# Six PSUM banks for the sums, row halves on GpSimd and earlier loads in a scan and mixture-of-experts kernel

## The chip, the cores and the metric

The kernel runs on one core of one Trainium2 chip. The metric is the time of one execution on the device in microseconds (us), the median of several. The engines are named as in the profile: PE is TensorE, ACT is ScalarE, DVE is VectorE, POOL is GpSimd, SP is SyncE.

## The reference

The input x is 8 x 512 rows of 256 numbers (4,096 rows), fp32.

```python
ah = tanh(a)                          # 256 numbers
y[b, t] = ah * y[b, t-1] + (b_vec * x)[b, t]
x = layernorm(x + y @ w_out.T + b_out)
logits = x @ router_w.T               # 8 experts
top_w, top_i = top_k(softmax(logits), 2); top_w = top_w / sum(top_w)
h = gelu(x @ w1[e], approximate=False)     # 256 -> 1024
x = layernorm(x + sum over the two experts of top_w * (h @ w2[e]))
```

## The kernel before

**Set-up.** ACT issues five loads (lines 614 to 618): a, b and b_out, 256 single elements each, then router_w, then w_out. One semaphore, `small_loaded`, counts all five, and ACT, DVE and PE wait for the whole of it (619, 788, 493). SP meanwhile issues three of the eight x chunks and the first expert's w1 (330 to 332), and later alternates x chunks with expert weights. PE transposes x chunk 0, w_out and router_w, then x chunk 1 (503), and forms small products (L507) that fold the router into the output projection. ACT scales them into `w_aug`.

**Stage 1** loops over eight chunks c of 512 rows, four tiles of 128 each. For a chunk, PE transposes x into two PSUM banks (L471; four banks hold two chunks), ACT copies them to SBUF (`copy_xT`, L592), DVE scans along time from PSUM (`scan`, L740), PE sums projection, residual and logits of each tile into one of four banks named `quad` (`project`, L484 to L489), DVE takes mean and variance (`statistics`, L750, L753), ACT takes the root (`deviation`, L598), DVE makes scale, shift and logits (`scales`, L759 to L762), ACT normalises a tile into `xs` (`normalise`, L606) and stores the chunk (`store_xs`, L611) to `xs_rows` in HBM. The sum of a tile waits until the same tile of the chunk before is normalised (480). All orders are written out by hand. ACT does for each chunk: root and normalise of two tiles, the sum of squares of one expert's w1 (`square`, L583), root and normalise of the other two, `copy_xT` of chunk c+2, store. DVE does: scan (c+1, first half), statistics, scan (second half), scales, statistics, scales, and after every odd chunk `choose` (L770 to L785), the top two experts of eight tiles.

**Routing.** DVE counts the rows of each expert and gives every row of every choice a slot (L812 to L849). Two rounds of one-hot matrices (L859 to L862) for 32 columns each follow, with `weight_scale(0)` and the tables of experts (L819 to L873) between the rounds; PE multiplies them (L533) so that each slot finds its row, and DVE turns the result into indices (L884 to L897) and signals `route_ready`. ACT squares w2 meanwhile and makes the high fp16 half of expert 0's weights (`split_high`, L655); DVE makes the low half (`split_low`, L878). SP copies `xs_rows` to the accumulator `acc_rows` once all chunks are stored.

**Expert stage.** 36 tiles of 256 slots are used. For tile j: POOL gathers fp32 rows (`gather`, L421) into `xgf`; ACT makes their high fp16 half times 2,048 (`xhi`, L675), DVE the low one (`xlo`, L911); SP transposes both with DMA (`transpose_g`, L357); PE multiplies by w1 in three products (`up`, L550 to L552) of 48 matmuls; ACT applies GELU (L682) in quarters; DVE splits the result (`split`, L921, L923); PE multiplies by w2 (`down`, L569 to L571), 48 matmuls; ACT scales by the routing weight (`copy_y`, L691), which POOL has gathered (`gather_w`, L431); POOL adds the rows to `acc_rows` by an indirect DMA (`scatter`, L443). `skewed` (42) writes the software pipeline of each engine out: stage (lag, f) handles tile s - lag in step s, in the order of the list. POOL's list is gather(s), scatter(s-3), gather_w(s-1). PE's is up(s-1), down(s-2). ACT's is xhi(s), gelu(s-1), the high halves of expert s's weights, copy_y(s-2); DVE's is

```python
[(0, xlo), (None, split_lows), (1, split)]
```

so in steps 1 to 7 the low halves of expert s (2 x L878) stand ahead of the split of tile s-1.

**The end.** ACT loads `acc_rows` in eight chunks, DVE, ACT and POOL (L458) normalise them (L939 to L955, L716), and SP stores the output.

## Time and profile before

| | us |
|---|---|
| median of 3 runs | 574.65 (573.78 to 575.06) |
| profiled execution, own time | 572.17 |
| its span | 570.2 |
| PE busy in the span | 463.2 (81%) |
| ACT, DVE, POOL busy | 256.4, 320.1, 302.6 |
| first sum of stage 1 | at 18.48 |
| first expert matmul | at 133.41 |
| load of the accumulator for the last norm | at 540.69 |
| mean granted PE clock | 0.92 of full speed |

The span is what the hardware profiler recorded of one execution; its own time is 2 us longer. PE busy is counted from matmuls whose ends are modelled. Idle time of an engine costs nothing by itself: what counts is which wait ends last.

### The profile page before, as it was taken

The page shows a single profiled execution, that of the slowest core. Times are in us where ns is not written, and L with a number is a line of the kernel's source. Part 1 is how long each engine was busy: PE and PEld are TensorE (multiplying, and loading weights), DVE is VectorE, ACT ScalarE, POOL GpSimd, SP SyncE. Part 2 cuts the span into 40 slices and gives each one's busy share as a digit, 9 for nine tenths or more (in the row PEclk, how much of TensorE's full clock was granted, in tenths as well). Part 3 has the DMA queues.
Part 4 walks back from the last instruction along what each step waited for, and adds up shares of the span by engine and source line. Part 5 has one row for each costly group of instructions (what it writes and reads, how often), then busy time and mean ns, then how long its engine had stood idle before and what let it go on. Part 6 is the DMA issues. An engine that isn't in the chain of part 4 may idle for free.

```text
span 570.2 us, 12481 instructions
## 1 busy us (share of the span) xinstructions
PE 463.2 (81%) x3861; PEld 410.4 (72%) x3862; DVE 320.1 (56%) x680; ACT 256.4 (45%) x412; POOL 302.6 (53%) x250
## 2 busy tenths in 40 slices
PE   2998864335788998999999999999999999999300
PEld 1987763334677777788888888888888888888300
DVE  0465666942778888646446446455356455464073
ACT  1556556933666666244243343343342443333054
POOL 3000020035067888667766777677677677673433
PEclk9998997556989999999999999999999999999855
DMA  8999803814133344435435445344344354351395
GB/s 300 295 331 394 303 37 112 331 22 82 21 66 57 56 64 65 89 58 82 75 64 84 72 69 88 74 70 78 74 68 81 72 81 76 67 92 22 42 377 210
DMA packets 73961, 67.01 MB, mean 118 GB/s; under 512 B 47496, under 2 KB 65424, under 8 KB 73872
## 3 DMA queue, kind: packets, MB, share of 16 engines
q1 hardware_dynamic: 54128, 38.84, 23.2%
q0 software_dynamic: 16128, 18.93, 21.5%
q10 hardware_dynamic: 3680, 8.93, 4.2%
q8 instruction: 14, 0.23, 0.2%
q14 instruction: 11, 0.09, 0.1%
HBM read 39.11 MB, written 22.32 MB: 108 GB/s over the span
## 4 chain that ended last, share of the span: by engine, by line
PE 59%; DVE 13%; ACT 8%; DMA 7%; POOL 6%; issue 5%; SPq 1%; ACTq 1%; POOLq 0%; DVEq 0%
PE bank L550 10%; PE bank L551 9%; PE bank L552 9%; PE quad L569 9%; PE quad L570 9%; PE quad L571 9%; POOL acc_rows L443 3%; ACT wbuf L583 2%; DMA acc_rows<-arena,idx 2%; DVE arena L740 2%; POOL desk L421 2%; ACT wbuf L716 2%; DMA wbuf<-L_attn_w_out 2%; DMA arena<-arena 2%; DVE wbuf L878 2%
## 5 line engine op out<-in xcount | busy, mean ns | idle before, releaser
L550 PE MATMUL bank<-arena,wbuf 128*128 128x256 f16 x576 | 158.9, 276 | 26.1 <-DMA arena<-arena 25.1
L443 POOL DMA_INDIRECT acc_rows<-arena,idx x72 | 127.3, 1768 | 84.7 <-ACT arena L691 66.6
L569 PE MATMUL quad<-wbuf,arena 128*128 x576 | 157.1, 273 | 3.4 <-DVE arena L923 2.4
L551 PE MATMUL bank<-arena,wbuf 128*128 128x256 f16 x576 | 158.7, 275 | 0.0
L552 PE MATMUL bank<-arena,wbuf 128*128 128x256 f16 x576 | 158.6, 275 | 0.0
L570 PE MATMUL quad<-wbuf,arena 128*128 x576 | 157.1, 273 | 0.0
L571 PE MATMUL quad<-wbuf,arena 128*128 x576 | 157.0, 273 | 0.0
L421 POOL DMA_INDIRECT desk<-xs_rows,idx x72 | 76.8, 1066 | 67.8 <-issue 67.8
L682 ACT ACTIVATE arena<-bank,unz 128x512 f32<-128x512 f32 x144 | 93.4, 682 | 42.0 <-PE bank L552 28.6
L923 DVE SCALAR_TENSOR_TENSOR arena<-arena,hs 128x512 f16<-128x512 f32 x144 | 108.6, 754 | 5.1
L911 DVE SCALAR_TENSOR_TENSOR arena<-desk,arena 128x512 f16<-128x512 f32 x36 | 24.8, 689 | 135.8 <-ACT arena L675 135.8
L431 POOL DMA_INDIRECT wsl<-w_rows,idx x72 | 79.1, 1098 | 25.9 <-issue 21.6
L691 ACT ACTIVATE arena<-quad,wsl 128x256 f32<-128x256 f32 x72 | 30.1, 469 | 136.8 <-PE quad L571 136.8
L550 PEld LDWEIGHTS bank<-arena,wbuf 128*128 x576 | 56.9, 99 | 35.7 <-issue 28.6
L921 DVE TENSOR_SCALAR arena<-arena,hs 128x512 f16<-128x512 f32 x144 | 72.6, 504 | 3.9 <-ACT arena L682 3.6
L569 PEld LDWEIGHTS quad<-wbuf,arena 128*128 128x128 f16 x576 | 56.3, 98 | 11.7 <-issue 4.8
L552 PEld LDWEIGHTS bank<-arena,wbuf 128*128 x576 | 57.0, 99 | 7.2
L551 PEld LDWEIGHTS bank<-arena,wbuf 128*128 x576 | 57.0, 99 | 6.9
L570 PEld LDWEIGHTS quad<-wbuf,arena 128*128 128x128 f16 x576 | 56.3, 98 | 6.8
L571 PEld LDWEIGHTS quad<-wbuf,arena 128*128 128x128 f16 x576 | 56.4, 98 | 6.4
L878 DVE SCALAR_TENSOR_TENSOR wbuf<-wbuf,ws 128x2048 f16<-128x2048 f32 x16 | 37.0, 2348 | 22.8 <-ACT wbuf L655 22.8
L675 ACT ACTIVATE arena<-desk 128x512 f16<-128x512 f32 x36 | 22.7, 629 | 57.5 <-DMA desk<-xs_rows,idx 57.5
(145 smaller groups left out, 420.2 us busy)
## 6 DMA issues: line engine op xcount, KB each, us to landing
wbuf<-L_ffn_w SPq DMA_DIRECT2D x16, 1024.0 KB, 10.4
arena<-L_attn_x SPq DMA_DIRECT2D x8, 512.0 KB, 5.7
wbuf<-acc_rows ACTq DMA_DIRECT2D x8, 512.0 KB, 7.3
out<-wbuf SPq DMA_DIRECT2D x8, 512.0 KB, 2.9
xs_rows<-arena ACTq DMA_DIRECT2D x4, 512.0 KB, 4.5
xs_rows<-wbuf ACTq DMA_DIRECT2D x4, 512.0 KB, 4.8
desk<-xs_rows,idx POOLq DMA_INDIRECT x72, 2.8
arena<-arena SPq DMA_TRANSPOSE x72
```

The costliest lines, as they stand in the source:

```text
L421: nc.gpsimd.indirect_dma_start(out=xgf[u][:, q, :], out_offset=None, in_=xs_rows, in_offset=column(0, j, q)).then_inc(xgf_loaded[u], 16)
L431: nc.gpsimd.indirect_dma_start(out=wsl[u][:, q:q + 1], out_offset=None, in_=w_rows, in_offset=column(1, j, q)).then_inc(wsl_loaded[u], 16)
L443: nc.gpsimd.indirect_dma_start(out=acc_rows, out_offset=column(2, j, q), in_=ys[u][:, q, :], in_offset=None, compute_op=ALU.add).then_inc( ...
L550: pe.matmul(o, w_hi, x_hi, start=(dc == 0), stop=False)
L551: pe.matmul(o, w_hi, x_lo, start=False, stop=False)
L552: last = pe.matmul(o, w_lo, x_hi, start=False, stop=(dc == DC - 1))
L569: pe.matmul(o, hh[u][:, hc, c], w_hi, start=(hc == 0), stop=False)
L570: pe.matmul(o, hh[u][:, hc, c], w_lo, start=False, stop=False)
L571: last = pe.matmul(o, hl[u][:, hc, c], w_hi, start=False, stop=(hc == HC - 1))
L682: act.activation(g[:, q, :], bank[q][:, :], ACT.Gelu, scale=unz[:, 0:1]).then_inc(gelu_done, 1)
L921: dve.tensor_scalar(hi, g[:, q, :], hs[:, 0:1], None, ALU.mult).then_inc(hh_done, 1)
L923: dve.scalar_tensor_tensor(out=lo, in0=g[:, q, :], scalar=hs[:, 0:1], in1=hi, op0=ALU.mult, op1=ALU.subtract).then_inc(h_ready, 1)
```

## The change

- w_out and router_w are loaded first, each with a semaphore of its own; the three vectors follow. SP issues two x chunks and waits for w_out before the third.
- x is transposed into two banks in place of four, one chunk ahead, by PE after the first sum of the chunk before. The sums get a ring of six banks (`pool6`), and a tile's sum waits for the tile six before it.
- The rows are normalised times 2,048 (eps and later scales are changed to match). POOL makes their high and low fp16 halves in stage 1 (`halves`), ACT stores them (`store_xh`) to a new array `xh_rows`, and the gather reads that straight into the fp16 tile. `xhi` and `xlo` of the expert stage are gone. The halves lie in the place of the seventh expert's w2, whose load waits for their store.
- ACT's `copy_xT(c+1)` comes at the top of chunk c's work, behind the stores of the chunk before. The exponential comes before the squares of w2, expert 0's high half of w1 after the first of them.
- The one-hots are made in four rounds of 16 columns; `weight_scale(0)` comes ahead of them, the tables behind them; `split_low(0, 0)` comes before the wait for PE's result, `split_low(1, 0)` before the pipeline.
- DVE's pipeline is split(s-1), then the low halves of expert s. ACT's steps are counted one earlier; its order within the expert stage is otherwise kept.

```diff
-        bank = [ctx.enter_context(nc.psum_tensor(f"bank{i}", [P, 512], F32)) for i in range(4)]
-        quad = ctx.enter_context(nc.psum_tensor("quad", [P, 4, 512], F32))
-        bank += [quad[:, i, :] for i in range(4)]
+        bank = [ctx.enter_context(nc.psum_tensor(f"bank{i}", [P, 512], F32)) for i in range(2)]
+        pool6 = ctx.enter_context(nc.psum_tensor("pool6", [P, RB, 512], F32))
+        bank += [pool6[:, i, :] for i in range(RB)]
...
+        xhl = [carve(wbuf[1][:, E - 1, :], last_slot, [FT, 2 * D], F16) for _ in range(HR)]
...
-            for c in range(XR):
-                load_x(c)
+            load_x(0)
+            load_x(1)
+            sp.wait_ge(wo_loaded, 16)
+            load_x(2)
...
-            for e in range(B - XR, E - 1):
+            for e in range(B - XR, E - 2):
                 load_w(1, e, w2_loaded)
+            for r in range(HR):
+                sp.wait_ge(xh_stored[r], 16 * (B // HR))
+            load_w(1, E - 2, w2_loaded)
             for r in range(SR):
                 sp.wait_ge(xs_stored[r], 16 * (B // SR))
             load_w(1, E - 1, w2_loaded)
...
-                apart(sp, xg_ready, j + 1)
+                apart(sp, xg_loaded[u], 32 * (half + 1))
...
+            def halves(c):
+
+                pool.wait_ge(norm_done, FT * (c + 1))
+                if c >= HR:
+                    pool.wait_ge(xh_stored[c % HR], 16 * (c // HR))
+                for h in range(2):
+                    t = slice(2 * h, 2 * h + 2)
+                    last = nc.gpsimd.tensor_copy(xhl[c % HR][:, t, 0:D], xs[c % SR][:, t, :])
+                last.then_inc(hi_done, 1)
+                pool.wait_ge(hi_done, c + 1)
+                for h in range(2):
+                    t = slice(2 * h, 2 * h + 2)
+                    last = nc.gpsimd.tensor_tensor(xhl[c % HR][:, t, D:2 * D], xs[c % SR][:, t, :],
+                                                   xhl[c % HR][:, t, 0:D], ALU.subtract)
+                last.then_inc(lo_done, 1)
+
+            for c in range(B - 1):
+                halves(c)
             pool.wait_ge(xT_done, 2 * B)
             nc.gpsimd.iota(iota_r, pattern=[[1, P], [0, NH]], base=0, channel_multiplier=0, **loose
                            ).then_inc(consts_made, 1)
+            halves(B - 1)
...
-                    pool.wait_ge(xg_ready, j - 1)
+                    pool.wait_ge(xgT_ready[u], 32 * half)
                 for q in range(SUB):
                     nc.gpsimd.indirect_dma_start(
-                        out=xgf[u][:, q, :], out_offset=None, in_=xs_rows, in_offset=column(0, j, q)
-                        ).then_inc(xgf_loaded[u], 16)
+                        out=xg[u][:, q, :], out_offset=None, in_=xh_rows, in_offset=column(0, j, q)
+                        ).then_inc(xg_loaded[u], 16)
...
-                    if c >= 2:
-                        pe.wait_ge(scan_done, 2 * (c - 2) + dc + 1)
+                    if c >= 1:
+                        pe.wait_ge(scan_done, 2 * (c - 1) + dc + 1)
                     for i in range(FT):
-                        last = pe.transpose(bank[2 * u + dc][:, i::FT],
+                        last = pe.transpose(bank[dc][:, i::FT],
...
+                    t = FT * c + i
+                    o = pool6[:, t % RB, 0:DE]
+                    if t >= RB:
+                        pe.wait_ge(norm_done, t - RB + 1)
...
+                    if i == 0 and c + 1 < B:
+                        transpose_x(c + 1)
 
             pe.wait_ge(ident_made, 1)
             transpose_x(0)
...
             last.then_inc(rwT_done, 1)
-            transpose_x(1)
...
-            for h in range(2):
+            for h in range(NPART):
                 pe.wait_ge(onehot_ready, h + 1)
                 for n in range(NH):
                     last = pe.matmul(bank[0][:, 0:NQ], row1h[h][:, :, n], col1h[h][:, :, n],
-                                     start=(h == 0 and n == 0), stop=(h == 1 and n == NH - 1))
+                                     start=(h == 0 and n == 0), stop=(h == NPART - 1 and n == NH - 1))
...
+                    act.wait_ge(lo_done, c - SR + 1)
...
+            def store_xh(c):
+                act.wait_ge(lo_done, c + 1)
+                act.dma_start(xh_c[c], xhl[c % HR]).then_inc(xh_stored[c % HR], 16)
+
+            act.dma_start(wo, w_out.rearrange("(c p) d -> p c d", p=P)).then_inc(wo_loaded, 16)
+            act.dma_start(rw, router_w).then_inc(rw_loaded, 16)
             with nc.allow_non_contiguous_dma(reason="three vectors, one element a partition"):
-                act.dma_start(ab[:, 0, :], a.rearrange("(c p) -> p c", p=P)).then_inc(small_loaded, 16)
-                act.dma_start(ab[:, 1, :], b.rearrange("(c p) -> p c", p=P)).then_inc(small_loaded, 16)
-                act.dma_start(ab[:, 2, :], b_out.rearrange("(c p) -> p c", p=P)).then_inc(small_loaded, 16)
-            act.dma_start(rw, router_w).then_inc(small_loaded, 16)
-            act.dma_start(wo, w_out.rearrange("(c p) d -> p c d", p=P)).then_inc(small_loaded, 16)
-            act.wait_ge(small_loaded, 16 * 5)
+                act.dma_start(ab[:, 0, :], a.rearrange("(c p) -> p c", p=P)).then_inc(vec_loaded, 16)
+                act.dma_start(ab[:, 1, :], b.rearrange("(c p) -> p c", p=P)).then_inc(vec_loaded, 16)
+                act.dma_start(ab[:, 2, :], b_out.rearrange("(c p) -> p c", p=P)).then_inc(vec_loaded, 16)
+            act.wait_ge(vec_loaded, 16 * 3)
...
-            copy_xT(1)
             act.wait_ge(zeros_made, 1)
             act.dma_start(acc_rows[N:N + SL, :].rearrange("(k p) n -> p k n", p=P), zeros).then_inc(dump_ready, 16)
             for c in range(B):
+                if c + 1 < B:
+                    copy_xT(c + 1)
                 deviation(c, 0)
                 normalise(c, 0)
                 if c < B - 1:
                     square(0, c, w1_loaded)
                 deviation(c, 1)
                 normalise(c, 1)
-                if c + 2 < B:
-                    copy_xT(c + 2)
                 store_xs(c)
+                if c >= 1:
+                    store_xh(c - 1)
...
             square(0, E - 1, w1_loaded)
+            act.wait_ge(gap_done, 1)
+            act.activation(gap[:, :], gap[:, :], ACT.Exp, scale=1.0 / XS).then_inc(exp_done, 1)
+            store_xh(B - 1)
             square(1, 0, w2_loaded)
-            act.wait_ge(gap_done, 1)
-            act.activation(gap[:, :], gap[:, :], ACT.Exp).then_inc(exp_done, 1)
-            for e in range(1, E):
-                square(1, e, w2_loaded)
             act.wait_ge(ws_ready, 1)
             act.wait_ge(res_done, NT)
             split_high(0, 0)
+            for e in range(1, E):
+                square(1, e, w2_loaded)
             act.wait_ge(ws_ready, 2)
             act.wait_ge(dump_ready, 16)
             split_high(1, 0)
-
-            def xhi(j, u, half):
-                act.wait_ge(xgf_loaded[u], 32 * (half + 1))
-                if later(j):
-                    apart(act, xgT_ready[u], 32 * half)
-                act.activation(xg[u][:, :, 0:D], xgf[u], ACT.Copy, scale=XS).then_inc(xhi_done, 1)
 
...
-                if s:
-                    for m in range(2):
-                        split_high(m, s)
+                for m in range(2):
+                    split_high(m, s + 1)
 
             act.wait_ge(route_ready, 1)
-            skewed(act, NJ, [(0, xhi), (1, gelu), (None, split_highs), (2, copy_y)], first=E,
+            skewed(act, NJ, [(0, gelu), (None, split_highs), (1, copy_y)], first=E - 1,
                    last=LAST, there=tiles_used(act))
...
+            weight_scale(0)
+            dve.tensor_scalar(unz[:, :], pow2[:, 0:1], 1.0 / (S_TOP * XS), None, ALU.mult)
+            dve.tensor_scalar(hs[:, :], ipow2[:, 0:1], S_TOP / 16, None, ALU.mult)
...
+            dve.wait_ge(lo_done, B)
 
             def over(v, n):
                 return v.unsqueeze(1).to_broadcast([P, n, NH])
 
-            for h in range(2):
+            for h in range(NPART):
                 link(dve.tensor_tensor(col1h[h], iota_r[:, 0:NQ, :], over(slj[:, h * NH:(h + 1) * NH], NQ),
                                        ALU.is_equal))
                 dve.tensor_tensor(col1h[h], col1h[h], over(code[:, h, :], NQ), ALU.mult)
                 dve.tensor_tensor(row1h[h], iota_r, over(slr[:, h * NH:(h + 1) * NH], P), ALU.is_equal
                                   ).then_inc(onehot_ready, 1)
-                if h == 0:
-                    weight_scale(0)
-                    dve.tensor_scalar(unz[:, :], pow2[:, 0:1], 1.0 / (S_TOP * XS), None, ALU.mult)
-                    dve.tensor_scalar(hs[:, :], ipow2[:, 0:1], S_TOP / 16, None, ALU.mult)
-                    link(dve.tensor_tensor(endt[:, :], base[:, :], nt[:, :], ALU.add))
-                    dve.tensor_scalar(used[:, :], endt[0:1, E - 1:E], float(NJ - LAST), None, ALU.max)
-                    link(dve.tensor_tensor(past[:, :, :], iota_j[0:1, :, :],
-                                           endt[0:1, :].unsqueeze(1).to_broadcast([1, NJ, E]), ALU.is_ge))
-                    link(dve.tensor_reduce(expf[:, :], past[:, :, :], AX.X, ALU.add))
-                    dve.tensor_scalar(expert[:, 0:NJ], expf[:, :], float(E - 1), None, ALU.min
-                                      ).then_inc(tables_ready, 1)
+
+            link(dve.tensor_tensor(endt[:, :], base[:, :], nt[:, :], ALU.add))
+            dve.tensor_scalar(used[:, :], endt[0:1, E - 1:E], float(NJ - LAST), None, ALU.max)
+            link(dve.tensor_tensor(past[:, :, :], iota_j[0:1, :, :],
+                                   endt[0:1, :].unsqueeze(1).to_broadcast([1, NJ, E]), ALU.is_ge))
+            link(dve.tensor_reduce(expf[:, :], past[:, :, :], AX.X, ALU.add))
+            dve.tensor_scalar(expert[:, 0:NJ], expf[:, :], float(E - 1), None, ALU.min).then_inc(tables_ready, 1)
...
+            split_low(0, 0)
             dve.wait_ge(place_done, 1)
...
-            split_low(0, 0)
 
             weight_scale(1)
...
-            def xlo(j, u, half):
-                dve.wait_ge(xhi_done, j + 1)
-                dve.scalar_tensor_tensor(out=xg[u][:, :, D:2 * D], in0=xgf[u], scalar=XS, in1=xg[u][:, :, 0:D],
-                                         op0=ALU.mult, op1=ALU.subtract).then_inc(xg_ready, 1)
...
             def split_lows(s):
-                if s == 0:
-                    split_low(1, 0)
-                else:
+                if s:
                     for m in range(2):
                         split_low(m, s)
 
-            skewed(dve, NJ, [(0, xlo), (None, split_lows), (1, split)], first=E, last=LAST, there=tiles_used(dve))
+            split_low(1, 0)
+            skewed(dve, NJ, [(1, split), (None, split_lows)], first=E, last=LAST, there=tiles_used(dve))
```

`weight_scale`, `split`, `up`, `down`, the last norm and the scatters are as before.

## Rows read from the trace of the kernel before

**Rows 1.** Window: us, PE, PEld, DVE, ACT, POOL busy (x), PE clock, DMA share, GB/s.

```profile
300.00:400.00 100.00, 100.00 (x919) 89.46 (x917) 52.18 (x88) 35.95 (x65) 72.25 (x59) 1.00 0.46 76
```

**Rows 2.** Timeline, set-up: start, us, engine, line, op, tiles [idle before].

```profile
13.07 0.20 ACT L620 ACTIVATE th<-ab 128x2 f32<-128x2 f32 x1 [8.36 <-DMA wbuf<-L_attn_w_out]
...
16.21 1.72 PE L507 MATMUL quad<-wbuf 128*128 128x8 f32 x8
...
18.48 1.24 PE L484 MATMUL quad<-wbuf,arena 128*128 128x264 f32 x2 [0.56 <-issue]
```

**Rows 3.** DMA queues from 5 to 7 us: packets, MB, share of 16 engines.

```profile
q10 hardware_dynamic: 297, 0.00, 8.3%
```

**Rows 4.** Timeline of chunks 1 and 2 in stage 1.

```profile
30.04 0.68 ACT L592 ACTIVATE arena<-bank,ab 128x512 f32<-128x512 f32 x1
...
38.91 0.69 ACT L592 ACTIVATE arena<-bank,ab 128x512 f32<-128x512 f32 x1
39.04 0.34 ACTq L611 DMA_DIRECT2D xs_rows<-arena  x1
...
40.89 1.25 DVE L740 TENSOR_TENSOR_SCAN arena<-th,bank 128x512 f32<-128x512 f32 x1
```

**Rows 5.** Chain of waits, last chunk and first gather: start, us, what.

```profile
83.39 1.27 PE quad L484 x2
...
91.23 0.44 DVE stats L750
...
124.99 2.83 DMA desk<-xs_rows,idx
```

**Rows 6.** POOL groups by shape: busy us, mean ns, idle before.

```profile
L458 POOL TENSOR_SCALAR wbuf<-wbuf,mv,rstd 128x256 f32<-128x256 f32 x8 | 9.8, 1222 | 15.4 <-DVE shift L955 15.4
...
L385 POOL COPY wbuf<-ident 128x128 f32<-128x128 f32 x1 | 0.3, 280 | 0.0
```

**Rows 7.** Line 939: ns min/median/max, first and last start.

```profile
L939 DVE BATCH_NORM_STATS2 stats<-wbuf x32: 394/410/429, 543.9 to 559.7; 128x6 f32<-128x256 f32 x32
```

**Rows 8.** Timeline of the routing and the first tile.

```profile
101.52 1.46 DVE L859 TENSOR_TENSOR arena<-arena,slj 128x2496 f16<-128x2496 f16 x1
...
106.59 0.16 DVE L819 TENSOR_REDUCE top<-bank 128x1 f32<-128x8 f32 x1
...
109.28 1.44 DVE L859 TENSOR_TENSOR arena<-arena,slj 128x2496 f16<-128x2496 f16 x1
...
114.47 4.84 PE L533 MATMUL bank<-arena 128*128 128x78 f16 x32 [2.84 <-DVE arena L862]
...
122.53 2.16 POOL L421 DMA_INDIRECT desk<-xs_rows,idx  x1 [46.15 <-issue]
...
129.32 2.62 SPq L357 DMA_TRANSPOSE arena<-arena  x2
...
133.41 0.39 PE L550 MATMUL bank<-arena,wbuf 128*128 128x256 f16 x1 [13.78 <-DMA arena<-arena]
```

**Rows 9.** Timeline of POOL in the expert stage.

```profile
159.18 2.87 POOL L443 DMA_INDIRECT acc_rows<-arena,idx  x1 [16.70 <-ACT arena L691]
...
192.10 0.95 POOL L421 DMA_INDIRECT desk<-xs_rows,idx  x1 [0.30 <-issue]
193.35 2.75 POOL L421 DMA_INDIRECT desk<-xs_rows,idx  x1 [0.30 <-issue]
...
244.63 1.97 POOL L443 DMA_INDIRECT acc_rows<-arena,idx  x1 [3.44 <-ACT arena L691]
```

**Rows 10.** Timeline of DVE beside it.

```profile
192.92 4.62 DVE L878 SCALAR_TENSOR_TENSOR wbuf<-wbuf,ws 128x2048 f16<-128x2048 f32 x2 [2.10 <-ACT wbuf L655]
```

**Rows 11.** Timeline of ACT at the first expert split.

```profile
141.69 3.88 ACT L655 ACTIVATE wbuf<-wbuf,ws 128x2048 f16<-128x2048 f32 x2
```

**Rows 12.** The page's costliest groups: busy us, mean ns, idle before.

```profile
L682 ACT ACTIVATE arena<-bank,unz 128x512 f32<-128x512 f32 x144 | 93.4, 682 | 42.0 <-PE bank L552 28.6
L923 DVE SCALAR_TENSOR_TENSOR arena<-arena,hs 128x512 f16<-128x512 f32 x144 | 108.6, 754 | 5.1
```

More of the change, by code:

```diff
@@ L506, in _ @@
                 for ec in range(DC):
-                    last = pe.matmul(quad[:, 2, dc * E:(dc + 1) * E], wo[:, ec, dc * P:(dc + 1) * P],
+                    last = pe.matmul(pool6[:, 5, dc * E:(dc + 1) * E], wo[:, ec, dc * P:(dc + 1) * P],
                                      rwT[:, ec, :], start=(ec == 0), stop=(ec == DC - 1))
@@ L597, in deviation @@
                 act.wait_ge(mv_done, 2 * c + h + 1)
-                act.activation(std[u][:, t], mv[u][:, t, 1], ACT.Sqrt, bias=eps1[:, 0:1]).then_inc(std_done, 1)
+                act.activation(std[u][:, t], mv[u][:, t, 1], ACT.Sqrt, bias=eps1[:, 0:1], scale=XS ** -2
+                               ).then_inc(std_done, 1)
             def normalise(c, h):
```

93 lines of the change are left out of this document (49 added, 44 removed).

## The prediction

> **What bounds the kernel now.** I read the chain of waits first, then windows of 10 us over the span, then timelines where a window showed TensorE idle. The steady expert stage is bound by TensorE: 919 matmuls in 100 us with no idle time [rows 1], so a tile of 96 matmuls takes 10.45 us, 5.2 for its up half and 5.2 for its down half. Nothing in the change touches that, so all that can be won lies in four stretches before it. The set-up, to 18.48 us, waits for w_out, which lands at 13.07 [rows 2]. Stage 1 runs in a ring through ACT and DVE: ACT copies the transposed x (L592), DVE scans, takes statistics and scales, ACT normalises and squares, and only then copies again; two such copies stand 8.87 us apart, and in the next round DVE's scan starts late at 40.89 because the choosing of experts is ahead of it [rows 4]. The routing goes from 101.52 to the first expert matmul at 133.41 [rows 8]. Last comes a ramp, in which the experts' weights are still being split: POOL's scatters 0 and 7 stand 85.45 us apart, 12.2 us a tile in place of 10.45 [rows 9]. There POOL is held up by DVE: a gather took 2.75 where the one before it took 0.95, and it ended 0.87 us after the first of two splits of 2.3 us each had ended [rows 9, 10].
>
> **Set-up.** The 768 four-byte packets of the three vectors are ahead of w_out in ACT's queue and go at 297 in 2 us beside the saturated queue of SP [rows 3]. With w_out first and SP held after two x loads, they are last and get part of the time alone. At 115 to 150 packets a us from about 5 us on they land between 10.2 and 11.7, in place of 13.07: I take 10.9, a gain of 2.2 (bounds 0.5 and 4, if the gate on SP helps not at all or fully). The tanh, the first copy and all scales wait for them as before. TensorE's small products (L507) no longer queue behind the transposes of chunk 1, which started them at 16.21, about 0.7 after their input: -0.7. Together **-2.9**.
>
> **Two banks for the transposes, six for the sums.** Chunk 1's transposes now follow the first sum of chunk 0, so its copy and scan, which DVE has ahead of chunk 0's statistics, come later: sum 3.0 at the low clock, transposes and copy 1.7, scan 1.2, against 5.6 from the first matmul to the first statistics now. That puts chunk 0 1.7 late, and 0.4 more for its store: **+2.1**, once. Afterwards the transposes are done before ACT wants them, by about 2 us at full clock. ACT's copy now stands behind the store of the rows, which waits for the last normalise, and behind the store of the halves. A store takes 0.34 to issue; now the copy goes ahead of it (38.91 and 39.04) [rows 4]. That is 0.9 more in a round; after odd chunks the choosing covers it (40.89), after 2 and 4 nothing does: **+1.8**. TensorE's sums never stood on this ring but in the last chunk, where all four wait for chunk 6's normalise: 83.39 to 91.23 [rows 5]. With six banks the first two need only the scan, 1.0 earlier: **-1.0**. If the clock stayed high there it would be 2.8.
>
> **Halves on POOL.** Eight times two copies and two subtractions of 128x512. The trace has a copy of 128x128 at 0.28 us and a tensor_scalar of 128x256 at 1.22 [rows 6], so one instruction lies between 1.1 (the copy's rate) and 2.4 or, with two tensor inputs at the slower rate, 4.9. I take 1.1 for a copy and 1.6 for a subtraction, 5.4 a chunk, nearer to the copy's row, since the slow row reads two operands per partition besides. That fits into 8.87, and the last ones end at about 99.5, before the one-hots want them. Their time costs nothing as long as DVE isn't slowed. DVE's statistics beside POOL's tensor_scalar took 394 to 429 ns, all 32 alike [rows 7], so the lower bound is zero; those have one tensor input, and no row shows DVE with two beside a POOL instruction that reads. The upper bound is DVE losing POOL's whole time in the choosing and the routing, 9 us. I take **+2.0**, nearer to the row. The Trainium skill, SBUF — State Buffer, "Who interferes with whom", says that a DVE instruction with two SBUF inputs contends with a GpSimd instruction that reads SBUF, and the second to come blocks fully; by that this term would be 7. By GPSIMD Engine Reference, 3.1, a tensor_tensor of 2,048 elements takes 4,497 ns, an estimate of 1.1 us for ours. The 3.7 MB more that are stored run under a DMA load that ends long before the weights are wanted.
>
> **Routing.** Now the one-hots start at 101.52, are broken by 2.7 us of scale and tables (106.59 to 109.28), the last matmuls run from 114.47 to 119.31 with the indices right behind [rows 8]. After: 1.4 us of scale first, then four quarters, 10.9 together, to 113.8; only the last quarter's 16 matmuls, half of 4.84, stand behind, to 116.2. Tables and the low split of the first expert fill the wait and overrun it, to 117.4: indices 1.9 earlier. POOL's first gather then has no split to wait for, 2.16 becomes about 0.95: 1.2. The copy and the subtraction after landing, 127.82 (124.99 + 2.83) [rows 5] to the transposes at 129.32 [rows 8], are gone: 1.4. Sum **-4.5**. Against it: the halves' store pushes the last two weight loads and the copy to the accumulator back 7 to 9 us, into the first gather; it can cost 0 to 3, I take **+1.0**. ACT's last squares end 1 to 3 us later, under the gather.
>
> **Ramp.** Counted from the first up matmul, U = 133.41. Now DVE splits the next expert before tile 0's hidden rows, so down(0) comes late, scatter 0 waits 16.7 us and starts at U+25.8 [rows 9]. ACT's two high splits take 3.88 [rows 11]; after the change DVE makes tile 0's halves at once, about 1.26 a quarter (0.75 of it L923) behind GELUs of 0.68 [rows 12]. up(0) keeps 7.6 (the last GELU, 0.68, ends at 141.69, where rows 11 begin), up(1) ends at U+13.8, down(0) at 19.0, scatter 0 is at 20.7. Rounds of POOL stay at 12.2, since the splits block it as before. Gather 4 ends at 30.7; landing and transposes take 6.1 (2.83 - 0.95 + 133.41 - 129.2) without the detour through ACT and DVE, so up(4), wanted at 39.9, has 3.1 in hand, up(5) 1.1, and up(6) to up(8) wait 1.0, 1.8 and 1.7. Scatter 7 comes at U+98.4, now U+111.2: -12.8. I give back 1.0 for a clock that may fall in these pauses: **-11.8**. Bounds: 4 (only down(0) earlier, then POOL's pace) and 13. From there to the end nothing changes: tiles at TensorE's pace, and the same last scatters and norm.
>
> **Sum:** -2.9 + 2.1 + 1.8 - 1.0 + 2.0 - 4.5 + 1.0 - 11.8 = -13.3. The profiled execution took 572.17 (span 570.2 and 2 around it), so 558.9. It lies 2.5 under the median of the three runs, 574.65, so the forecast is **561.3**.
>
> **Rivals.** (a) DVE and POOL block each other where both read SBUF. POOL's copies start while DVE still chooses (it holds the scan until 40.89 [rows 4]), and each small two-input instruction can wait for one of POOL: of the two copies' 2.2 I take 1.7 more after chunks 1, 3 and 5, all exposed, and some 2 in the routing, 5 beyond my term: 566.3. For it is that POOL already waits for DVE's splits; against it that no DVE row of before grew. Chance 0.25. (b) The ramp stays at POOL's pace throughout: the gathers are served no sooner, since each comes after a scatter. Then only the earlier down(0) and the missing waits of up(1) to up(2) count, about 4 of 11.8: 569.1. For it: the mean round of 12.2 is POOL's own; against it: two steps that stood in ACT's and DVE's queues behind the splits are gone from each gather's way. Chance 0.18. (c) Slower: POOL's halves become the pace of stage 1. At the tensor_scalar's rate per input (2.44 the copy, 4.9 the subtraction) a chunk takes 14.6, eight from 30.04, the end of chunk 0 [rows 4], end at 147, and the one-hots, which wait for the last, start 44 late: 605. It turns the sign from 10.7 us a chunk, 2.7 an instruction. Against it is the copy's row. Chance 0.04. (d) Nothing comes of it: vectors land as late as before, and collision of gather and copy, port and stores take the rest: 574. Chance 0.05. My forecast has 0.45; 0.03 is left for better than 557.
>
> **Range.** It must take in (a) and (b) and the bounds of set-up and ramp: 556 to 570. About 0.2% is what a measurement can tell from no change, 1.1 us. Faster: 0.45 + 0.25 + 0.18 + 0.03 and a part of (d), 0.92; same 0.03; slower 0.05.
>
> **What would show it.** Tanh at 10.9 and the first sum near 15.6; copies of x every 9.7 us in even rounds and 10.2 in odd; POOL's four instructions under 6 us a chunk, DVE's two-input rows unchanged; indices near 117.5 and the first up matmul 4 us before 133; scatter 0 some 21 us after it; TensorE pauses of 1 to 2 us at up(6) to up(8) and none after. I am wrong if POOL's halves last over 8 us a chunk, if choosing stretches beyond 4 us, or if scatters 0 to 7 with U still span 111 us.

## The result and the profile after

| | before | after |
|---|---|---|
| median, us | 574.21 (570.39 to 575.06, 4 runs) | 564.88 (564.44 to 566.94, 4 runs) |
| profiled execution, its span | 572.17, 570.2 | 564.46, 562.6 |
| mean granted PE clock | 0.923 | 0.915 |

The ratio is 0.9849, with a 95% interval of 0.9815 to 0.9884: 9.3 us faster by the medians, where 13.3 was forecast. The profiled executions, in which the time is followed below, lie 7.7 apart, since that of before took 2.0 less than its median and that of after 0.4 less.

I compare the same places in both traces, in order of time. **Set-up**, timeline of the kernel after (start, us, engine, line, operation, tiles; in brackets the idle time before and what ended it):

```profile
6.93 0.20 ACT L659 ACTIVATE th<-ab 128x2 f32<-128x2 f32 x1 [2.15 <-DMA ab<-L_attn_b_out]
...
11.90 1.24 PE L518 MATMUL pool<-wbuf,arena 128*128 128x264 f32 x2 [0.56 <-issue]
```

and the DMA queues from 5 to 7 us (packets, MB, share of the 16 engines):

```profile
q1 hardware_dynamic: 122, 0.43, 64.4%
q10 hardware_dynamic: 816, 0.00, 22.3%
```

The first sum comes 6.6 earlier than in [rows 2]; the forecast was 2.9. In the same two microseconds 816 packets of the vectors' queue pass, where 297 did [rows 3] with SP's queue at 90.5%. They don't pass evenly: 575 of them go from 5.5 to 6, where SP's queue is at 31.5%, and all have gone by 6.5. So the gate on SP works almost in full, and the tanh comes at 6.93, not at 10.9.

**Stage 1.** The same view after chunk 1, the choosing of experts (DVE) and the halves (POOL) side by side:

```profile
33.52 0.65 DVE L805 MAX8 desk<-desk 128x8 f32<-128x8 f32 x8
...
34.61 1.24 POOL L432 CAST wbuf<-arena 128x512 f16<-128x512 f32 x2 [5.92 <-ACT arena L641]
34.74 0.63 DVE L811 TENSOR_TENSOR desk<-desk,rev 128x64 f32<-128x64 f32 x1
35.40 0.22 DVE L812 TENSOR_REDUCE k<-desk 128x8 f32<-128x64 f32 x1
...
35.93 2.27 POOL L437 TENSOR_TENSOR wbuf<-arena,wbuf 128x512 f16<-128x512 f32 x2
35.96 1.21 DVE L815 SCALAR_TENSOR_TENSOR desk<-desk 128x64 f32<-128x64 f16 x1
37.20 0.22 DVE L817 TENSOR_REDUCE k<-desk 128x8 f32<-128x64 f32 x1
37.45 0.82 DVE L818 TENSOR_TENSOR desk<-rev,k 128x64 f16<-128x64 f32 x1
...
38.45 1.25 DVE L774 TENSOR_TENSOR_SCAN arena<-th,bank 128x512 f32<-128x512 f32 x1
```

Before, the same three instructions stood beside an idle POOL:

```profile
37.99 0.64 DVE L770 MAX8 desk<-desk 128x8 f32<-128x8 f32 x8
...
39.21 0.22 DVE L776 TENSOR_TENSOR desk<-desk,rev 128x64 f32<-128x64 f32 x1
...
39.98 0.22 DVE L780 SCALAR_TENSOR_TENSOR desk<-desk 128x64 f32<-128x64 f16 x1
...
40.49 0.22 DVE L783 TENSOR_TENSOR desk<-rev,k 128x64 f16<-128x64 f32 x1
```

Look at where the long ones end. L815 starts with POOL's first subtraction, 35.93, and ends at 37.17, just behind that one (half of 2.27, over at 37.07); L818 ends at 38.27, just behind the second, over at 38.20. By these rows a DVE instruction with two inputs in SBUF waits for POOL's to finish, while L812 and L817, with one input, keep their 0.22. From the start of the choosing to the next scan 2.9 have become 4.9. The halves themselves are cheap: 3.5 a chunk, against 5.4 in the forecast.

**Routing**, timeline of the kernel after:

```profile
107.57 0.81 DVE L898 TENSOR_TENSOR arena<-arena,slj 128x1248 f16<-128x1248 f16 x1
...
121.98 0.22 DVE L920 TENSOR_SCALAR va<-bank 128x78 int32<-128x78 int32 x1
...
125.16 1.20 POOL L455 DMA_INDIRECT arena<-xh_rows,idx  x1 [24.01 <-issue]
126.62 1.01 SPq L362 DMA_DIRECT2D w_rows<-wab  x2
126.67 0.98 POOL L455 DMA_INDIRECT arena<-xh_rows,idx  x1 [0.30 <-issue]
...
133.19 5.24 SPq L370 DMA_TRANSPOSE arena<-arena  x4
...
138.03 0.39 PE L583 MATMUL bank<-arena,wbuf 128*128 128x256 f16 x1 [16.26 <-DMA arena<-arena]
```

The one-hots start 6.05 later than in [rows 8], though the last normalise (96.06, before 92.79) is only 3.3 later. From them to the indices it takes 14.41, before 17.83. Then comes the surprise: from the issue of the second gather to the first transpose it takes 6.52. Before it was 124.99 to 129.32 [rows 5, 8], 4.33, of which 2.83 was the landing and the rest ACT's copy and DVE's subtraction. So the first expert matmul comes 4.6 later than before. **Ramp**, POOL's timeline after:

```profile
159.14 2.49 POOL L477 DMA_INDIRECT acc_rows<-arena,idx  x1 [13.80 <-ACT arena L726]
...
237.68 1.63 POOL L477 DMA_INDIRECT acc_rows<-arena,idx  x1 [2.06 <-ACT arena L726]
```

Scatters 0 and 7 stand 21.1 and 99.7 behind the first expert matmul, before 25.8 and 111.2 [rows 8, 9]: for scatter 7 that is 11.6 less. Behind them 0.8 more is won, to the load of the accumulator (540.69, after 532.97), and the end is the same.

### The profile page after: what moved, and what is told of

Read it like the earlier page. It is cut to its first block, busy times and chain, and to the rows that moved or that the text cites. A ratio compares the mean times of both kernels' runs of the same rounds, so it can differ in the third digit from the quotient of the medians.

```text
span 562.6 us, 12353 instructions
## 1 busy us (share of the span) xinstructions
PE 463.5 (82%) x3861; PEld 412.7 (73%) x3862; DVE 311.9 (55%) x650; ACT 243.4 (43%) x376; POOL 324.3 (58%) x285
## 4 chain that ended last, share of the span: by engine, by line
PE 62%; DVE 12%; ACT 7%; DMA 7%; issue 5%; POOL 4%; ACTq 1%; SPq 1%; POOLq 0%; DVEq 0%
PE pool L604 10%; PE pool L602 10%; PE pool L603 10%; PE bank L583 5%; PE bank L584 5%; PE bank L585 5%; PE pool L583 5%; PE pool L585 5%; PE pool L584 5%; DMA arena<-xh_rows,idx 2%; ACT wbuf L750 2%; ACT wbuf L616 2%; DVE arena L774 2%; DMA arena<-arena 2%; POOL acc_rows L477 2%
## 5 line engine op out<-in xcount | busy, mean ns | idle before, releaser
L477 POOL DMA_INDIRECT acc_rows<-arena,idx x72 | 120.4, 1672 | 79.6 <-ACT arena L726 60.9
L602 PE MATMUL pool<-wbuf,arena 128*128 x576 | 157.0, 273 | 1.1 <-issue 1.1
L603 PE MATMUL pool<-wbuf,arena 128*128 x576 | 157.0, 273 | 0.0
L604 PE MATMUL pool<-wbuf,arena 128*128 x576 | 157.0, 273 | 0.0
L455 POOL DMA_INDIRECT arena<-xh_rows,idx x72 | 74.0, 1028 | 47.5 <-issue 44.7
L583 PE MATMUL bank<-arena,wbuf 128*128 128x256 f16 x288 | 79.7, 277 | 21.6 <-DMA arena<-arena 20.7
L726 ACT ACTIVATE arena<-pool,wsl 128x256 f32<-128x256 f32 x72 | 30.2, 471 | 145.6 <-PE pool L604 145.6
L584 PE MATMUL bank<-arena,wbuf 128*128 128x256 f16 x288 | 79.7, 277 | 0.0
L585 PE MATMUL bank<-arena,wbuf 128*128 128x256 f16 x288 | 79.6, 276 | 0.0
L583 PE MATMUL pool<-arena,wbuf 128*128 128x256 f16 x288 | 78.5, 273 | 0.0
L584 PE MATMUL pool<-arena,wbuf 128*128 128x256 f16 x288 | 78.5, 273 | 0.0
L585 PE MATMUL pool<-arena,wbuf 128*128 128x256 f16 x288 | 78.5, 273 | 0.0
L717 ACT ACTIVATE arena<-bank,unz 128x512 f32<-128x512 f32 x72 | 49.4, 687 | 53.0 <-PE bank L585 53.0
L717 ACT ACTIVATE arena<-pool,unz 128x512 f32<-128x512 f32 x72 | 49.5, 687 | 43.7 <-PE pool L585 43.0
L602 PEld LDWEIGHTS pool<-wbuf,arena 128*128 128x128 f16 x576 | 56.4, 98 | 8.0 <-issue 1.4
L603 PEld LDWEIGHTS pool<-wbuf,arena 128*128 128x128 f16 x576 | 56.4, 98 | 6.6
L604 PEld LDWEIGHTS pool<-wbuf,arena 128*128 128x128 f16 x576 | 56.4, 98 | 6.5
L583 PEld LDWEIGHTS bank<-arena,wbuf 128*128 x288 | 28.5, 99 | 26.6 <-issue 23.0
```

The lines of the kernel that those rows point to most:

```text
L455: nc.gpsimd.indirect_dma_start(out=xg[u][:, q, :], out_offset=None, in_=xh_rows, in_offset=column(0, j, q)).then_inc(xg_loaded[u], 16)
L477: nc.gpsimd.indirect_dma_start(out=acc_rows, out_offset=column(2, j, q), in_=ys[u][:, q, :], in_offset=None, compute_op=ALU.add).then_inc( ...
L583: pe.matmul(o, w_hi, x_hi, start=(dc == 0), stop=False)
L584: pe.matmul(o, w_hi, x_lo, start=False, stop=False)
L585: last = pe.matmul(o, w_lo, x_hi, start=False, stop=(dc == DC - 1))
L602: pe.matmul(o, hh[u][:, hc, c], w_hi, start=(hc == 0), stop=False)
```

## The experiments

What is called less or more than after compares medians with 564.88. All ratios are against the kernel before, which ran beside each group: its median was 574.04 beside e1 to e4, 573.81 beside e5 to e8 and 572.86 beside e9 to e12. A difference of medians of two groups can so be off by some 1.3, and where it matters the ratios are compared too. U is the start of the first expert matmul.

**e3, POOL writes but doesn't read.** The expert input is zeros in place of the rows' halves: POOL's four instructions of a chunk become memsets.

```diff
-                    last = nc.gpsimd.tensor_copy(xhl[c % HR][:, t, 0:D], xs[c % SR][:, t, :])
+                    last = nc.gpsimd.memset(xhl[c % HR][:, t, 0:D], 0.0)
...
-                    last = nc.gpsimd.tensor_tensor(xhl[c % HR][:, t, D:2 * D], xs[c % SR][:, t, :],
-                                                   xhl[c % HR][:, t, 0:D], ALU.subtract)
+                    last = nc.gpsimd.memset(xhl[c % HR][:, t, D:2 * D], 0.0)
```

> The changed kernel with POOL's copy and subtraction of stage 1 replaced by fills with zero of the same size, which only write. It leaves the expert stage's input out. Theory: DVE's two-input instructions waited for POOL instructions that read. The choosing goes from 4.9 back to 2.9 us after chunks 1, 3 and 5 and some 1.4 us are saved behind chunk 7, and the copies of x stand 8.2 us behind the late scans: 6 to 8 us less than the changed kernel, 557 to 559, and DVE's rows at 0.22 us again. Rival: DVE is held by something else in the new order (waits on the sums, the stores): durations stay at 0.6 to 1.2 us, and the time within 1 us of the changed kernel.

Measured: 555.26 (554.9 to 557.03), ratio 0.969 [0.9663, 0.9716], 9.6 less than after. The timelines of POOL and DVE in e3, the same instructions as above:

```profile
34.15 0.98 POOL L432 MEMSET wbuf<- 128x512 f16 x2 [7.44 <-ACT arena L640]
...
34.29 0.22 DVE L810 TENSOR_TENSOR desk<-desk,rev 128x64 f32<-128x64 f32 x1
...
35.06 0.22 DVE L814 SCALAR_TENSOR_TENSOR desk<-desk 128x64 f32<-128x64 f16 x1
...
35.57 0.23 DVE L817 TENSOR_TENSOR desk<-rev,k 128x64 f16<-128x64 f32 x1
```

They are short again, and L810, with two inputs, runs right through a memset: POOL's writes don't hold DVE, and what does is in the copies and subtractions that read. From the first sum to the last normalise e3 takes 76.9, before 74.3, after 84.2; from there to the one-hots 10.1, after 11.5. By e3 what DVE loses to POOL's reads, called the port here, costs 7.3 + 1.4 = 8.7. The 2.6 that are left against before are close to what entry, stores and last chunk were forecast at together (+2.1 + 1.8 - 1.0 = 2.9). The memsets are also shorter than what they replace (0.49 against 0.62 and 1.13), so e3 alone doesn't separate reading from length; the next experiment keeps POOL's work whole.

**e5, the halves behind the choosing.** POOL makes those of an odd chunk only when DVE has done with it.

```diff
                 pool.wait_ge(norm_done, FT * (c + 1))
+                if c % 2 and c < B - 1:
+                    pool.wait_ge(both_ready, c // 2 + 1)
```

> The changed kernel, where POOL begins the halves of chunks 1, 3 and 5 only once DVE has finished choosing (a wait on both_ready). Theory: the choosing takes 2.9 us to the next scan again instead of 4.9, three times, and POOL's 3.5 us then lie beside scans and statistics, which have one input in SBUF: about 6 us less than the changed kernel, 558 to 560, and DVE's rows 0.22 us in those three choosings, still long behind chunk 7. Rival: the conflict only moves to the two-input instructions of the scales (1.1 us were seen once): 1 to 3 us less.

Measured: 559.15 (558.4 to 560.56), ratio 0.9766 [0.9727, 0.9806], 5.7 less than after, with the last normalise at 91.17. In the choosing after chunk 1 the same three instructions take 0.22, 0.22 and 0.23 (L813, L817, L820 of e5), though POOL does the same work, only later: its cost is a matter of when it works, as the theory had it. From the first sum to the last normalise it takes 78.9, so 5.2 of the 7.3 are gone, and the 1.4 behind chunk 7 stay. A little of the conflict moves to the scales: at 39.85 in e5 a two-input L796 takes 0.58 beside a subtraction, 0.16 without.

**e6, the stores behind the copy.** ACT issues the stores of rows and halves after its copy of the next chunk's x.

```diff
                     copy_xT(c + 1)
+                if c >= 1:
+                    store_xs(c - 1)
+                if c >= 2:
+                    store_xh(c - 2)
...
-                store_xs(c)
-                if c >= 1:
-                    store_xh(c - 1)
```

> The changed kernel with ACT's stores of a chunk issued behind the next copy of x. Theory: the two issues (0.33 and 0.45 us, and the drain before them) stand in the ring only after even chunks, where 1.0 to 1.5 us were lost twice, and 0.5 once in the first: 2 to 3.5 us less than the changed kernel, 561.5 to 563. Rival: the copy waits for TensorE's sums there (a release by them was seen in 48.13): under 1 us.

Measured: 557.98 (556.38 to 561.66), ratio 0.9759 [0.971, 0.9808], 6.9 less than after: far more than expected. In the rounds without choosing the copies stand 8.86, 8.86 and 8.95 apart again (the first from 23.82 to 32.68; in after 9.93, 10.10 and 10.00), but that isn't all of it. POOL's waits from 25 to 80 us (what waits, for what: us in total, times, longest):

```profile
POOL wbuf L432 <- ACT wbuf L641: 8.6, 1, 8.6
POOL wbuf L432 <- DMA xh_rows<-wbuf: 7.3, 1, 7.3
```

Since the halves' store is issued later, POOL waits 7.3 once for its buffer, and chunk 3's halves fall outside the choosing, where DVE's rows are all 0.22. The edit thus took part of the port's cost along.

**e9, both edits.** e5 and e6 together.

> The changed kernel with both edits of stage 1: POOL's halves of odd chunks behind the choosing, and the stores behind the copy of x. Theory (two costs of their own, the port and the queue, of which the second edit alone had already taken chunk 3's part of the first): the last normalise comes near 86 (89.85 with the stores alone, 91.17 with the halves alone, 96.06 with neither), the time is 554 to 556. Rival (one cost, seen twice): the last normalise near 89.5 and 557 to 558, as with the stores alone.

Measured: 553.67 (552.49 to 556.57), ratio 0.9679 [0.9621, 0.9737]; the last normalise at 87.04. That is 4.1 before e5's, 0.9 of it an earlier first sum, so the stores cost 3.2 there. There are two costs, and not one seen twice. This version is 11.2 faster than after by the medians (9.8 by the ratios); only e10 and e12 below, which can't be told from it, are as fast. From the first sum to the last normalise it takes 75.7, 1.4 more than before: that is what entry and last chunk cost without port and stores, forecast +2.1 - 1.0. The two can be read singly as well: the copy of chunk 2's x starts 13.67 behind the first sum in after (25.57) and 11.56 behind it before (30.04), +2.1; and from the normalise of chunk 6's last tiles to that of chunk 7's it takes 5.42 (90.64 to 96.06) in place of 6.41 (86.38 to 92.79), -1.0.

**e4, the set-up alone**, in the kernel before.

```diff
-            for c in range(XR):
-                load_x(c)
+            load_x(0)
+            load_x(1)
+            sp.wait_ge(wo_loaded, 16)
+            load_x(2)
...
+            act.dma_start(wo, w_out.rearrange("(c p) d -> p c d", p=P)).then_inc(wo_loaded, 16)
+            act.dma_start(rw, router_w).then_inc(rw_loaded, 16)
             with nc.allow_non_contiguous_dma(reason="three vectors, one element a partition"):
...
```

> The kernel before with only the loads reordered: w_out and the router first, the third x chunk behind w_out. Theory: the tanh comes at 6.9 in place of 13.1 and the first sum at 12.4 to 13 in place of 18.5; nothing later waits for a load, so all of it lasts: 5 to 6 us less than before, 568 to 569.5. Rival: the weights' loads, which fill the queues to 67 us, are only held back by the gate, and a chunk waits for its x later: less than 3 us.

Measured: 564.49 (562.77 to 565.51), ratio 0.983 [0.9801, 0.9859]. It misses the expectation on the good side: the first sum comes at 11.40, 7.1 earlier, U 6.6 earlier and the end of the profiled execution 6.7 earlier, so nearly all of it lasts; the medians say 9.6. This part by itself brings as much as the whole change. Which share the order of the loads has in it, and which the wait of SP, no run separates.

**e7, the copy to the accumulator behind tile 0's transposes**, in the kernel after.

```diff
-            sp.dma_start(acc_rows[0:N, :]...
...
                 for q in range(SUB):
                     sp.dma_start_transpose(...
+                if isinstance(j, int) and j == 0:
+                    sp.dma_start(acc_rows[0:N, :]...
```

> The changed kernel with SP issuing the copy of the rows to the accumulator behind the transposes of tile 0 instead of before the first gather. Theory: the first gather's landing of 6.4 us was the copy's traffic; it goes back to 2.8, and the transposes to 4.1, so the first up matmul comes 14 us behind the indices (16.05 in the changed kernel, and 12.2 to 12.5 if all of it goes): 3 to 4.4 us less, 560.5 to 562. The copy is done before scatter 0. Rival: the gathers and transposes of tiles 1 and 2 now run beside the copy and TensorE waits for them instead: within 1.5 us.

Measured: 572.98 (570.3 to 574.71), ratio 0.9991 [0.9962, 1.0019]; 8.1 more than after, where 3 to 4.4 less was expected. From the second gather's issue to the first transpose, 126.44 to 132.58 in the timeline of e7, it still takes 6.14 with no copy under way:

```profile
126.39 1.00 SPq L360 DMA_DIRECT2D w_rows<-wab  x2
132.58 2.61 SPq L368 DMA_TRANSPOSE arena<-arena  x2
135.23 0.60 SPq L371 DMA_DIRECT2D acc_rows<-xs_rows  x1
```

The trace of after says why: the copy, issued at 106.04, takes 18.8 to land, so it is over near 124.8, before the second gather is issued at 126.67, and from there to the first transpose SP's queue moves 2,080 packets and 0.03 MB in all. The copy never was beside this landing. In e7 it is moved to where it is in the way: the later tiles' transposes now run into it. TensorE's timeline of e7:

```profile
153.20 0.39 PE L584 MATMUL bank<-arena,wbuf 128*128 128x256 f16 x1 [8.03 <-DMA arena<-arena]
```

The first line of the same timeline shows another suspect: the store of the rows' weights, issued with the second gather. In the kernel before it was issued at 126.23, 1.24 behind the second gather; here the two go together.

**e8, e5 and e6 and e7 together**, run before e9.

> The last three together. If they are independent: 11 to 13 us less than the changed kernel, 552 to 555. If one takes the other's cover (ACT's copy is then behind DVE's choosing only, or the halves end too late for the store): 8 to 10 less.

Measured: 563.32 (562.74 to 565.72), ratio 0.9845 [0.9803, 0.9887]. The last normalise comes at 86.87 and U at 127.99, but scatter 7 at U + 108.5, in e9 at U + 98.7. The late copy costs 9.8, and hides what stage 1 won; the expectation, 552 to 555 or 8 to 10 less than after, missed.

**e10, the weights stored later.** As e9, with that store behind tile 0's transposes.

```diff
             sp.wait_ge(wab_ready, 1)
-            with nc.allow_non_contiguous_dma(reason="runs of four weights"):
-                for k in range(K):
-                    sp.dma_start(w_rows[k * N:(k + 1) * N, :]...
...
+                if isinstance(j, int) and j == 0:
+                    with nc.allow_non_contiguous_dma(reason="runs of four weights"):
+                        for k in range(K):
+                            sp.dma_start(w_rows[k * N:(k + 1) * N, :]...
```

> As e9, and the store of the rows' weights, thousands of packets of 16 bytes, issued by SP behind tile 0's transposes and no longer just ahead of them. Theory (these packets keep tile 0's gathered rows from landing): from the issue of the second gather to the first transpose 3 to 4 us in place of the 5.5 to 6.5 that every kernel with the direct gather showed, first up matmul 1.5 to 2.5 earlier, 552 to 554, less what POOL's first gather of weights gives back by waiting for the store. Rival (the landing is slow for another reason, such as the fp16 rows themselves or DVE's split beside the gather): again 5.5 to 6.5, and the time within 1 of e9.

Measured: 554.17 (552.44 to 554.78), ratio 0.9676 [0.9626, 0.9726]. The DMA queues (packets, MB, share of 16 engines) from the second gather's issue to the first transpose, in e9, 117.6 to 123.2:

```profile
q0 software_dynamic: 113, 0.33, 49.9%
q1 hardware_dynamic: 2080, 0.03, 18.6%
```

and in e10, 117.6 to 120.5:

```profile
q0 software_dynamic: 96, 0.26, 30.3%
```

The gathers' own packets are about as many, and take 49.9% of 5.6 us in the one and 30.3% of 2.9 in the other: they are held up beside 2,080 packets of 16 bytes. (Before, where the store's packets came in the last part of the landing, 96 packets took 30.8% of 2.83 us, as in e10.) Without these 117.58 to 120.49 is 2.91 in place of 5.54, and U comes 2.1 earlier. So the theory holds for the landing. It doesn't for the time, which is that of e9: POOL's timeline of e10 shows the first gather of weights waiting for the store that now comes later, with all gathers behind it in the queue. The gather of tile 2 is issued at 131.63, in e9 at 127.43, and scatter 7 stands at U + 100.2 in place of U + 98.7, so 1.5 of the 2.1 is lost again.

```profile
128.95 1.12 POOL L468 DMA_INDIRECT wsl<-w_rows,idx  x1 [6.36 <-DMA w_rows<-wab]
```

**e12, the copy first.** As e9, with SP issuing the copy ahead of the last two weight loads and of the wait for the halves' store, at 92.76 in place of 97.02.

> As e9, but the copy to the accumulator goes ahead of the last two weight loads and of the wait for the halves' store, so it is issued about as much earlier as it was pushed back. Theory (copy and first gather collide, 1 to 2 us): landing of the second gather about 4, U 1 to 2 earlier than in e9, 552.5 to 554. Rival (it is not the copy that slows the landing): the same 5.5 to 6.5 from second gather to first transpose, time within 1 of e9.

Measured: 554.16 (552.32 to 555.38), ratio 0.9661 [0.9608, 0.9714], as e9, and 5.78 from the second gather to the first transpose. It doesn't tell cleanly about the landing: the last load of w2 was issued at 109.28 (e10: 95.92), the scale of w2 came late, and SP stood waiting for the weights while the gather landed. The chain of waits of e12:

```profile
109.71 8.26 DMA wbuf<-L_ffn_w
...
123.26 0.37 SPq L362
```

**e1, the old order of DVE's splits**, in the kernel after, and **e2, the new order alone**, in the kernel before.

```diff
-            skewed(dve, NJ, [(1, split), (None, split_lows)],
+            skewed(dve, NJ, [(None, split_lows), (1, split)],
```

```diff
-            skewed(dve, NJ, [(0, xlo), (None, split_lows), (1, split)],
+            skewed(dve, NJ, [(0, xlo), (1, split), (None, split_lows)],
```

> The changed kernel with DVE's order of before in the ramp: the low halves of expert s ahead of the split of tile s-1. Theory: the order made most of the ramp's gain, because DVE and ACT then form a ring (DVE's two low splits wait for ACT's high splits, which wait for the GELUs, which wait for DVE's split of the tile before). The rounds of scatters 0 to 7 go from 11.2 back towards 12.2 us less the 0.7 of the copy that is gone, about 11.5 to 12, and scatter 0 to U+25; scatter 7 stands at U+105 to U+109 in place of U+99.7, so the kernel takes 6 to 9 us more, 571 to 574. Rival: POOL's own pace makes the rounds and the direct gather made the gain; then only the first tile is late, at most 2.6 us more, 565 to 567.5.

> The kernel before with DVE's new order alone: split of tile s-1, then the low halves of expert s; the copy and subtraction of the gathered rows stay. Theory: most of the ramp's 11.4 us comes from the order, so scatter 7 moves from U+111 to U+102 to U+105 and the kernel takes 6 to 9 us less, 565 to 568. Rival (direct gather counts most): 1 to 3 us less, 571 to 573.

Measured: e1 571.03 (569.73 to 572.05), ratio 0.9959 [0.994, 0.9977], scatter 0 at U + 26.2 and scatter 7 at U + 107.4. e2 567.19 (565.39 to 569.91), ratio 0.9877 [0.9842, 0.9912], U + 21.5 and U + 107.4, a miss by some 2 to 5 in the profile, though its median is as expected (the profiled execution was its longest). The waits from 133 to 262 us, first of e1:

```profile
ACT arena L717 <- DVE arena L953: 35.1, 28, 4.0
DVE wbuf L913 <- ACT wbuf L695: 33.9, 7, 17.7
```

then of the kernel after:

```profile
PE bank L583 <- DMA arena<-arena: 20.7, 4, 16.3
...
DVE wbuf L913 <- ACT wbuf L695: 1.8, 3, 0.6
...
ACT arena L717 <- DVE arena L953: 0.6, 1, 0.6
```

In e1 DVE stands 33.9 for ACT's high splits with tile work behind it, and ACT stands 35.1 for DVE; the new order breaks this ring, and almost nothing is left of it. In the kernel after TensorE waits three times more for transposes once tile 0 is there, 1.91, 0.54 and 1.95 (at U + 52.8, 74.6 and 87.2), 20.7 - 16.3 = 4.4 in all, where the forecast had 1.0, 1.8 and 1.7: the sum is right, the single waits are not.

**e11, no halves.** The kernel before with e4's and e2's edits.

> The kernel before with two parts of the change only: the loads in the new order and the order of DVE's splits; sums, transposes, gather and one-hots as before, no halves in stage 1. Theory (set-up worth 9.5, order 7.0, of each other independent since one ends before the first expert matmul and the other begins there): 556 to 559, scatter 0 at U+21.5 and scatter 7 at U+107, that is, 6 to 8 faster than the whole change. Rival (the halves are what lets the ramp use the order): 560 to 563.

Measured: 556.63 (555.16 to 559.71), ratio 0.9723 [0.9662, 0.9785]. By the medians the order is worth 7.9 on top of e4 and 6.9 by itself, by the ratios 6.1 and 7.1: within what these can tell, the two are independent. They are 8.2 faster than the whole change by the medians and 7.2 by the ratios, whose intervals don't overlap: the rest of it, as it stands, is a loss. e9 is 3.0 below e11 by the medians, with intervals that overlap. Its scatter 7 is at U + 98.7 where e11's is at U + 103.8, so the direct gather is worth 5.1 there, but U is 1.4 later (127.42 and 126.04).

## Why the prediction was right, and where it wasn't

Direction and range held. The median, 564.88, lies 3.6 above the forecast of 561.3 and nearer to rival (a)'s 566.3; for the profiled execution the sum was 5.6 too good. Luck has a part in that: port and collision were 10.1 too low together, and the set-up, 3.7 better than forecast for a reason of its own, hides over a third of it. By its terms, in us:

| term | forecast | measured | from |
|---|---|---|---|
| set-up | -2.9 | -6.6 | first sum, 18.48 and 11.90 |
| entry, stores, last chunk | +2.9 | +2.6 | e3 against before |
| port | +2.0 | +8.7 | after against e3; 7.3 in stage 1, 1.4 behind it |
| routing | -4.5 | -4.4 | indices -2.0, gather issue -1.0, landing without the weights' store -1.4 (e10) |
| collision at the first gather | +1.0 | +4.4 | 6.52 less 2.91, and 4.84 less 4.09 |
| ramp | -11.8 | -11.6 | scatter 7 against U |
| behind it | 0 | -0.8 | load of the accumulator |
| sum | -13.3 | -7.7 | |

The indices' -2.0 are 25.92 less 26.56 from the last normalise, and the port's 1.4 taken out.

- **Set-up.** The mechanism was right and the size wrong. I took a rate of 115 to 150 packets a us from a row beside a saturated queue, and gave the gate "part of the time alone". They went at 408 a us, and at 1,150 in the half microsecond in which SP's queue was at 31.5%. So the tanh came 6.1 earlier and not 2.2, and behind it the small products gave 0.4 of the 0.7. The upper bound of 4 was the error: it left no room for a queue that is nearly free. The size is known to about half a microsecond: the kernels with this set-up have their first sum at 11.1 to 12.2.
- **Port: the step that failed.** "I take +2.0, nearer to the row" leaned on statistics beside a tensor_scalar, that is on one input each, although the same sentence said that no row showed two. In place of it the two-input DVE instructions that met a POOL read waited for its end. Rival (a), at 566.3 and a chance of 0.25, had the mechanism and nearly the size (5 beyond the term, measured 6.7 by e3 and 4.6 by e5, with the 1.4 behind stage 1). The Trainium skill, SBUF — State Buffer, "Who interferes with whom", says that such a pair locks each other out; by that rule the term would have been 7, as the prediction says beside its own. This case's runs agree with it: 0.22 became 1.21 in the profile of after and 0.22 again in e3 and e5.
- **POOL's halves** were feared for their length (rival c). A copy takes 0.62 and a subtraction 1.13. The estimate of 1.1 for the subtraction, from the Trainium skill, GPSIMD Engine Reference, 3.1, agrees with that; my own term took 1.6. The copy is nearly twice as fast as the 1.1 that I took. The length was never the point, the place was. The stores add 4.2 MB (eight of 512 KB) and not the 3.7 of the prediction; nothing of the sum hung on it.
- **Stores.** The forecast counted 0.9 for each of two rounds without choosing. There are three, and they grew by 1.1, 1.2 and 1.1 (9.93, 10.10 and 10.00 between copies of x in after, 8.87, 8.86 and 8.92 before). Their net cost was 3.2 between e5 and e9; in e3 only 1.1 is left for them, its 2.6 less the 1.4 of e9. The table's +2.6 and +8.7 are e3's shares: in stage 1, 7.3 for the port and 1.1 for the stores. By e5 and then e9 they are 5.2 and 3.2. Why the two divide differently stays open; their sum, 8.4, is the same.
- **Collision.** The mechanism was wrong here too. The forecast had a price for a collision with the copy, which was pushed back 9.1 (96.93 to 106.04) and still landed before the second gather was issued. e7 takes it away and 6.14 stay of 6.52; e10 takes the weights' store away and 2.6 of 5.54 goes. The prediction moved this store without naming it. Before, the low split of 2.35 us stood between indices and weights, and the store came 6.9 behind the indices (119.35 to 126.23); the change puts the split ahead, and it comes 4.6 behind them (121.98 to 126.62), beside the second gather. The size is less sure than the cause. e1 is the same kernel up to U, and its profile shows 5.70 for the landing and 4.19 from the first transpose to the first matmul, where after has 6.52 and 4.84: by e1 the term is 2.9, and the other 1.5 is what one execution differs from another.
- **Routing and ramp** came out near their sums. No run takes the routing's parts singly; they are read from the two profiles. Rival (b), gathers no sooner than before, is out: behind tile 0 TensorE's pauses for transposes fell from six, 11.3 in all, to three. That the order of DVE's two stages carries most of it is shown by e1, e2 and e11.
- **Rival (d)**, nothing comes of it, is out for the set-up by e4.

## What to carry to other kernels

Work moved to an idle GpSimd isn't free: look at which two-input VectorE instructions will run beside it, and place it where there are none; here a wait of one line gave back 5.7 us. Before work is moved off a queue, price every small store that will then be issued together with the transfer on the path, by its packets and not by its bytes. And test the parts alone: set-up and order, two small edits, gave a ratio of 0.9723, and the whole change with them 0.9849.

## What the runs showed of the hardware that I had not expected

- A DVE instruction of 0.22 us took 1.21 beside a POOL subtraction of 1.13: it waited for the whole of it. DVE's reductions with one input were not held up.
- The vectors' queue, nearly all packets of four bytes, passed 408 packets a us with SP's queue at 64.4% of the engines (575 in half a microsecond with it at 31.5%), and 149 a us with it at 90.5%.
- 2,080 packets of 16 bytes, 0.03 MB, beside the landing of the first gathered rows made it 5.5 us (e9) in place of 2.9 (e10, 0.26 MB).
